# New step orders for an encoder and an attention, and an attention mask tile built behind the first moments

## The diff under test

The strings ORDER and A_ORDER are replaced by others with the same letters in the same numbers, so each stream keeps its own inner order and only the way in which the streams are interleaved changes. In the attention's prologue the write of the diagonal into the mask tile moves from ahead of the first steps to a place behind the first tokens' moments, and with it the wait for the identity and the scales, which stood ahead of the clearing of the mask.

```diff
-ORDER = "jeehemehememhmepmemhemheepheejmeppmememefmepmmfefmjmpjemmfmffefmepemfemfmmpmfmfjjfp"
+ORDER = "hjmemehememehmepmehemheejeepphmejempemjefeepemfmefmfepmfmfmefmmpmmfmmfemfemffjmpjp"
...
-A_ORDER = "qqvqqvwmeswmmsswmswmrsvqvvmermsmsrrsprreeeeeeemesmrrpsemmrsmpsmsprsmresmmmsrrspspeerermemlsprssqqqpxrrpeemresmmrrpsseerleeeememsspeperremrsmsmrpmrrsspreeerermmrmsspemsrsmqrsqrpremesrmrmmsmprsrsmrrrspsrqqsprrqqxppeeeemsmmsprrmsmssmprserepreermrmsmrrpsmrsprseeeerrrreeeememrprssreemmsmsprrrsrperreeepemmssmpsmmpsrrrrpprrpsrsrpxrr"
+A_ORDER = "qqqqvwmmsswmmsswmmssvqmswemsmsveermesvemmssvermmsmsspeereerrmmmsspsrmsmrrsrqspqqxrrppreeeepeemsmmrprsmmrrslsprrrspeerreereeeeremmssmpmmsmsrppsmsremrsrrrpsmrsmsrpsrprleerrreeeeeemmmrspmssqqprspsqqqqxpprereemremsrrsprrerememsrspreeerrerrerermmmpsspmrmrssrmpssmmrssrprmmsmrprsspreemesmsperererrrpreereeerremsmmprrpppsrspsxrrrprr"
...
                         (moments, normalise)[step[1]](R, it)
                         if R is R_AHEAD and step[1] == 0:
+                            v.wait_ge(fixed_in, 32)
+                            nc.vector.tensor_scalar(masks[:, 4 * P:5 * P], ident[:, :], -BIG, None, ALU.mult).then_inc(ready, 1)
+                            v.wait_ge(ready, 2)
                             v.wait_ge(near_hi, 1)
                             nc.vector.tensor_tensor(part_of(wqk_lo)[:, :, :, 0:NEAR], raw_qk[:, :, :, 0:NEAR],
...
-            v.wait_ge(fixed_in, 32)
             nc.vector.memset(masks[:, :], 0.0).then_inc(ready, 1)
             v.wait_ge(ready, 1)
-            nc.vector.tensor_scalar(masks[:, 4 * P:5 * P], ident[:, :], -BIG, None, ALU.mult).then_inc(ready, 1)
-            v.wait_ge(ready, 2)
             steps(R_AHEAD, 0)
```

More of the change, by code:

```diff
@@ L155, in freed @@
         return name, self.reached(it, name, i)
-ORDER = "jeehemehememhmepemhemheepheejmeppmememefmepmmfefmjmpjemmfmffefmepemfemfmmpmfmfjjfp"
+ORDER = "hjmemehememehmepmehemheejeepphmejempemjefeepemfmefmfepmfmfmefmmpmmfmmfemfemffjmpjp"
 JOBS = ("tx", "qk", "v", "max", "maxt", "exp", "nt", "ot", "wo", "ft", "f1", "f2")
@@ L994, in head_slot @@
     return 2 * slot_of(batch, h // 2) + h % 2
-A_ORDER = "qqvqqvwmeswmmsswmswmrsvqvvmermsmsrrsprreeeeeeemesmrrpsemmrsmpsmsprsmresmmmsrrspspeerermemlsprssqqqpxrrpeemresmmrrpsseerleeeememsspeperremrsmsmrpmrrsspreeerermmrmsspemsrsmqrsqrpremesrmrmmsmprsrsmrrrspsrqqsprrqqxppeeeemsmmsprrmsmssmprserepreermrmsmrrpsmrsprseeeerrrreeeememrprssreemmsmsprrrsrperreeepemmssmpsmmpsrrrrpprrpsrsrpxrr"
+A_ORDER = "qqqqvwmmsswmmsswmmssvqmswemsmsveermesvemmssvermmsmsspeereerrmmmsspsrmsmrrsrqspqqxrrppreeeepeemsmmrprsmmrrslsprrrspeerreereeeeeremmssmpmmsmsrppsmsremrsrrrpsmmrsmsrpsrprleerrreeeeeemmmrspmssqqprspsqqqqxpprereemremsrrsprrerememsrspreeerrerrerermmmpsspmrmrssrmpssmmrssrprmmsmrprsspreemesmsperererrrpreereeerremsmmprrpppsrspsxrrrprr"
 ROUTE = ([("r", x) for x in ("stats", "rsqrt", "norm")] + [("r", "gate", i, h) for i, _ in TILES for h in range(4)]
```

## What the kernel has to compute

```python
def layer(h, p):                                   # text encoder, 4 layers, B=8, S=512, D=192, H=12, dk=16
    q, k, v = heads(h @ wq + bq_), heads(h @ wk + bk_), heads(h @ wv + bv_)
    scores = jnp.einsum('bhqd,bhkd->bhqk', q, k) / jnp.sqrt(jnp.float32(dk))
    attn = jax.nn.softmax(scores, axis=-1)
    o = jnp.einsum('bhqk,bhkd->bhqd', attn, v)
    h = _ln(h + o @ wo + bo_, g1_, bn1_)
    ff = jax.nn.relu(h @ w1 + b1_) @ w2 + b2_
    return _ln(h + ff, g2_, bn2_)
...
def _L0_attn_ref(x, W_qkv, scale, W_out, b_out):   # x = layernorm(h), N = 561, H, DH = 12, 64
    dots = jnp.einsum('bhid,bhjd->bhij', q, k) * scale[None, :, None, None]
    dots = jnp.where(jnp.eye(n, dtype=bool)[None, None], MASK_VAL, dots)
    out = jnp.einsum('bhij,bhjd->bhid', _softmax(dots), v)
    return out.transpose(0, 2, 1, 3).reshape(b, n, h * d) @ W_out.T + b_out
...
h = jnp.concatenate([_L0_tok_ref(x, ...), _L0_txt_ref(x_txt, ...)], axis=1)
h = h + _L0_attn_ref(_layernorm(h), ...)
h = h + _L0_ffn_ref(_layernorm(h), ...)
```

## Baseline

| | before |
|---|---|
| median of 3 runs | 3879.96 us (3867.5 to 3884.82) |
| the profiled execution's own time | 3872.15 us |
| span of the profile | 3870.4 us |
| mean granted TensorE clock | 0.962 of full speed |
| TensorE busy | 3522.7 us (91%) |
| VectorE busy | 2421.2 us (63%) |
| ScalarE busy | 2118.1 us (55%) |
| GpSimd busy | 1129.3 us (29%) |

### Profiler output for the unedited kernel

How to read it: one execution, slowest core, us unless ns; L and a number is a source line. 1 busy time by engine, 2 the same in 40 slices (tenths; PEclk the granted TensorE clock), 3 DMA queues, 4 the chain that set the end, 5 groups by cost and what they waited for, 6 DMA issues and landing times. The chain is left out here.

```text
span 3870.4 us, 56739 instructions
## 1 busy us (share of the span) xinstructions
PE 3522.7 (91%) x21536; PEld 2441.4 (63%) x21536; DVE 2421.2 (63%) x4986; ACT 2118.1 (55%) x3283; POOL 1129.3 (29%) x1040
## 2 busy tenths in 40 slices
PE   4899999999999999999999659999999999939998
PEld 3355555555555555555555457887887887729998
DVE  6566665666666666666665265767767767734444
ACT  1545454545555455555554248778778778714333
POOL 6223232323233323332332221121221122134444
PEclk8899999999999999999999869999999999969999
DMA  7332433333343424342432731121111111116663
GB/s 184 94 117 84 119 92 102 99 107 105 90 110 94 119 81 118 92 121 79 115 89 65 231 79 27 35 52 27 48 47 33 43 47 40 32 67 169 172 172 96
DMA packets 240272, 357.28 MB, mean 92 GB/s; under 512 B 43600, under 2 KB 138352, under 8 KB 235904
## 3 DMA queue, kind: packets, MB, share of 16 engines
q1 hardware_dynamic: 216000, 289.50, 26.7%
q0 software_dynamic: 23232, 63.36, 6.2%
q10 hardware_dynamic: 768, 0.79, 0.1%
HBM read 230.97 MB, written 107.36 MB: 87 GB/s over the span
## 5 line engine op out<-in xcount | busy, mean ns | idle before, releaser
L650 DVE TENSOR_REDUCE mx<-ring 128x2 f32<-128x1024 f32 x768 | 920.5, 1222 | 448.5 <-PE ring L407 441.8
L537 ACT ACTIVATE probs<-ring 128x1024 f32<-128x1024 f32 x768 | 766.7, 1024 | 440.1 <-PE ring L420 434.1
L1777 DVE CUSTOM_DVE_ANT_0 a_ring<-a_ring,a_masks 128x561 f32<-128x561 f32 (+1 forms) x480 | 351.7, 755 | 189.3 <-PE a_ring L1427 186.5
L407 PE MATMUL ring<-k_stack,q_stack 48*128 48x512 f32 x1536 | 366.5, 482 | 69.1 <-DVE mx L650 45.2
L420 PE MATMUL ring<-q_stack,k_stack 64*128 64x512 f32 x1536 | 352.3, 477 | 61.5 <-DVE mx L650 39.3
L1482 ACT ACTIVATE a_ring<-a_ring,a_nmx 128x561 f32<-128x561 f32 (+1 forms) x480 | 333.9, 696 | 133.7 <-DVE a_nmx L1777 128.8
L434 PE MATMUL acc<-probs,vals 128*32 128x512 f32 x3072 | 376.2, 608 | 0.6 <-ACT probs L537 0.6
L1307 POOL TENSOR_SCALAR_AFFINE_SELECT a_probs<-a_probs 128x256 f32<-128x256 f32 (+1 forms) x240 | 95.5, 398 | 919.5 <-ACT a_probs L1520 919.5
L407 PEld LDWEIGHTS ring<-k_stack,q_stack 48*128 48x128 f32 x1536 | 146.2, 191 | 286.3 <-DVE mx L650 103.5
L1520 ACT ACTIVATE a_probs<-a_ring 128x561 f32<-128x561 f32 (+1 forms) x480 | 274.0, 636 | 96.2 <-PE a_ring L1427 94.0
L420 PEld LDWEIGHTS ring<-q_stack,k_stack 64*128 64x128 f32 x1536 | 142.1, 189 | 282.7 <-issue 87.4
(11 more groups left out here) (250 smaller groups left out, 7057.1 us busy)
## 6 DMA issues: line engine op xcount, KB each, us to landing
q_stack<-qk_scratch SPq DMA_DIRECT2D x576, 64.0 KB, 2.4
k_stack<-qk_scratch SPq DMA_DIRECT2D x576, 64.0 KB, 2.4
qk_scratch<-qk_hi SPq DMA_DIRECT2D x32, 768.0 KB, 3.6
qk_scratch<-qk_lo SPq DMA_DIRECT2D x32, 768.0 KB, 5.2
a_q_hm<-a_q_hl SPq DMA_DIRECT2D x48, 280.5 KB
a_k_hh<-a_k_hh SPq DMA_DIRECT2D x48, 280.5 KB
tokens<-h_out SPq DMA_DIRECT2D x33, 384.0 KB, 2.9
h_in<-tokens SPq DMA_DIRECT2D x32, 384.0 KB, 4.0
```

The source lines that it names most:

```text
L407: last = nc.tensor.matmul(buf[:, r, :], q_st[s][terms, t, P * i:P * i + P], k_st[s][terms, t, :], start=True, stop=True)
L537: nc.scalar.activation(probs[n % 2][:, pair:pair + 2, x // 2, :], buf[:, :, :], ACT.Exp, scale=DK ** -0.5).then_inc(act, 1)
L650: nc.vector.tensor_reduce(mx[s][:, i, :].rearrange("p (r t) -> p r t", r=2)[:, :, t], buf[:, :, :], AX, ALU.max).then_inc(dve, 1)
L1777: nc.vector.tensor_tensor_reduce(own, own, masks[0:r, 4 * P - P * i:4 * P - P * i + N], -1.0, LARGEST, ALU.add, ALU.min, nmx[0:r, i, h:h + ...
```

## On the chip

Faster: a run takes 3.7% less time than it did.

The changed kernel took 3731.63 us (median of 4 runs, 3729.33 to 3734.66) against 3878.11 us before (4 runs, 3867.5 to 3884.82): a ratio of 0.9625, 95% interval 0.9602 to 0.9649. It is 146 us faster, where 40 us were forecast.

The account below looks back on a forecast made before the run. The prediction took TensorE to set the encoder's pace, with waits for ring buffers that VectorE or ScalarE had yet to empty. 3880 us less 36 (encoder) and 4 (attention's start), 0 for the attention's order, gave 3840 us, range 3800 to 3876.

Parts of the forecast that it names:

- The mechanism: Encoder: TensorE sets the pace, with small waits for ring buffers VectorE or ScalarE must empty, about 3.9 us each 64 us.
- the encoder's term: Encoder's new order: waits of 2.7 instead of 3.9 us, so 1.2 us a half, times 30 full halves: 36 us off.
- The size of the waits that stay: Encoder half in the new order, walked: some 1.7 us in the dense opening, about 1 us behind it.
- The attention's start: Attention's prologue: moments go first if tokens have landed, an estimated 4 us earlier; more if GpSimd's work leaves a gap.
- The attention's own order: Attention's batches: TensorE busy 198.64 of 200 us, so the second order gives or costs only a few us; taken as 0.
- The way to the other side: Encoder: the new opening adds 1 us of waiting per half instead of taking it, about 3908 us; slower given 0.11.

## Looking back

### Why the direction was right and the size wrong

The main cause of the measured gain is the encoder's new order: with it alone the kernel took 3755.94 us instead of 3874.39, ratio 0.9693 (0.9665 to 0.972), some 118 of the 146 us. A half turn of the encoder (a half, for short) fell from 65.0 us to 61.3 us with the same instructions, because TensorE's idle time in it fell from 4.2 to 1.1 us.

**The mechanism was named rightly.** The prediction said that TensorE sets the encoder's pace and loses time in short waits for ring buffers which VectorE and ScalarE still have to empty, and that a better interleaving takes some of them away. The waits from 400 to 2000 us fell from 98 to 33 us. The rows of VectorE show how. Before, three maxima followed each other without a pause three times a half, and TensorE's longest waits (0.85, 0.39, 0.76 and 0.47 us in the half from 1405.61 us) fall beside these runs of three (timeline: start, us, engine, line, idle before):

```profile
1427.18 3.49 DVE L650 TENSOR_REDUCE mx<-ring 128x2 f32<-128x1024 f32 x3 [0.39 <-PE ring L407]
...
1433.69 3.49 DVE L650 TENSOR_REDUCE mx<-ring 128x2 f32<-128x1024 f32 x3
```

In the changed kernel they come singly or in pairs, and VectorE waits for TensorE ahead of most of them:

```profile
1474.02 1.23 DVE L650 TENSOR_REDUCE mx<-ring 128x2 f32<-128x1024 f32 x1 [0.59 <-PE ring L407]
...
1480.18 1.23 DVE L650 TENSOR_REDUCE mx<-ring 128x2 f32<-128x1024 f32 x1 [0.88 <-PE ring L407]
1481.96 1.23 DVE L650 TENSOR_REDUCE mx<-ring 128x2 f32<-128x1024 f32 x1 [0.56 <-PE ring L407]
```

VectorE's work is the same, 42.2 us busy in a half before and 42.5 after; what changed is when it comes. That the maxima's cost mattered is shown by the old order with each row maximum cut to half its columns (0.69 instead of 1.22 us): its half took 63.6 us.

**The step that failed is the encoder's term, 36 us forecast, 114 us measured.** It was put as 1.2 us a half times 30 halves; the ordinary half measured 3.6 us less. Three things were missed.

- The size of the waits that stay. The forecast walked the new order by hand and left 2.7 us of waits in a half: 1.7 us in the dense opening, as before, and 1 us behind it. The trace of the changed kernel shows three waits, 0.19 and 0.18 us in the opening and 0.39 us ahead of the first qk product; all idle time together, the small gaps included, is 1.1 us. The opening's waits did not stay: they fell from 1.4 to 0.4 us, and those behind it from 2.6 to 0.4.
- The sum took the listed waits for all that an order can save. Busy time fell too, from 60.79 to 60.20 us a half, most of it in the max products: 11.02 us before and 10.49 after for the same 48, both at full clock. What shortens them was not tried by itself.
- The granted clock was not in the sum at all. Four halves of the profile before lasted 68.1 us or a little more instead of 65.0, about 13 us together, for the clock fell to half in them (windows of 4 us from the long half that begins at 613.24 us; PE busy, ..., granted clock in the column ahead of the DMA share):

```profile
612.00:616.00 4.00, 2.91 (x19) 1.51 (x17) 2.75 (x8) 3.84 (x5) 2.50 (x2) 1.00 0.54 166
616.00:620.00 4.00, 3.95 (x14) 2.12 (x14) 2.93 (x4) 2.61 (x3) 3.97 (x3) 0.51 0.33 106
620.00:624.00 4.00, 4.00 (x26) 2.31 (x28) 2.45 (x2) 2.19 (x3) 3.14 (x3) 0.63 0.40 92
...
636.00:640.00 4.00, 2.76 (x21) 1.02 (x13) 3.61 (x4) 2.34 (x3) 3.84 (x3) 1.00 0.00 0
640.00:644.00 4.00, 4.00 (x20) 2.21 (x24) 1.51 (x3) 2.91 (x3) 0.44 (x1) 0.57 0.00 0
```

TensorE was busy for 2.91 of 4 us at full clock, and the next 4 us ran at 0.51, which is the 1.2 GHz level of its 2.4; the same again from 636 us, with 2.76 us busy ahead of the fall. An ordinary half of the same profile has the same waits in its opening and kept its clock:

```profile
1404.36:1408.36 4.00, 2.93 (x19) 1.50 (x17) 2.75 (x8) 3.83 (x5) 2.49 (x2) 1.00 0.47 141
1408.36:1412.36 4.00, 3.58 (x22) 2.13 (x22) 3.79 (x5) 2.85 (x3) 3.97 (x3) 1.00 0.32 105
```

So the waits go before the falls but do not settle them; what picks the four halves stays open. With the new order no clock below full was granted from 400 to 1800 us. That fewer waits keep the clock up is argued and not shown: with the old opening ahead of the new rest the opening's waits were there and no half was long. The Trainium skill's page "TensorE: Matmul & The Clock Gate", section "A second HAM failure mode: psum-queue depth-cycling", says that a kernel which cycles through PSUM buffers can idle so often for short moments that its clock swings between the two levels; this trace agrees as far as the four long halves go, with 0.51 behind the opening of one. The time of the old order differs from run to run with the clock. Over 13 runs the kernel before took 3866.9 us at a mean clock of 0.965 to 3899.0 us at 0.952; the changed one stayed within 3729.3 to 3734.7 us over 4, at 0.965 to 0.966.

For the encoder in sum: the 28 halves that follow its start took 115.7 us less together, of which the four long ones are about 13 and 28 times 3.6 us, some 102, nearly all the rest; the start and the last halves give 1.6 us back, which makes 114.1. With the encoder's order alone the encoder ended 119.1 us earlier; the 5 us between the two are one of the last halves, which took 64.4 us with a granted clock of 0.87 in the whole change and 59.6 us in that run.

**The attention's start was given 4 us and brought 15.3** (from the attention's first GpSimd instruction, which marks the encoder's end, to TensorE's first transpose). The prediction named the earlier moments, and also that a gap in GpSimd's work might bring more, but priced only the first. The normalising began 4.3 us earlier after the encoder's end, and the other 11.0 us are that gap. It lasted 16.27 us before because VectorE stood behind GpSimd's clearing and casts: the five GpSimd instructions beside it took 4.77 + 1.89 + 1.49 + 4.49 + 3.43 = 16.1 us. With the mask in its old place, and GpSimd made to wait for the normalising, it took 1.53 us and TensorE's first transpose came 14.6 us after the encoder's end instead of 29.2. The moved mask write reaches nearly the same (13.9 us) by luck of timing: GpSimd's clearing begins 5 us earlier after the encoder's end, its weights have not landed when it is through, and VectorE finishes its 5.26 us in that pause. The Trainium skill's page "SBUF — State Buffer", section "Who interferes with whom", says that VectorE and GpSimd share a pair of ports to the memory which one instruction holds to its end while the other stands still, and counts `tensor_scalar` among the VectorE operations that can ask for it; the runs here agree with 16.27 us beside GpSimd and 1.53 us without it. By itself the move brought the kernel to 0.9974 (0.995 to 0.9998) of the time before.

**The attention's own order was given 0 and brought about 8 us,** read as the difference of that stage, from TensorE's first transpose to the expert blocks' (1210.7 us, against 1219.0 before and 1217.5 to 1219.9 in five other traces with the old attention order, the one with the lower clock left out); the 1217.5 is the run with the mask's move alone, so some 7 to 8 us are the order's. It was not run by itself, so this is a comparison of traces. The forecast took TensorE's busy share, 198.64 of 200 us, to leave nothing to win. Over the stage TensorE was busy 1145.9 us before and 1136.6 after with the same number of products, and idle 73 and 74 us, so the share was no floor: the gain there is shorter busy time and not fewer waits; what shortens it stays open.

**The way to the other side did not come.** The prediction feared that the new opening would add 1 us of waits a half, about 3908 us in all (its own terms, 30 halves and 4 us off at the attention's start, give 3906). With the old order's opening (one max step moved up to make the counts fit) ahead of the new rest, a half took 63.1 us instead of 61.3: the new opening ahead of this rest takes waits away. An opening by itself is no safe gain, though: the same new letters ahead of the old rest met VectorE later with the end of the half before, and had waits of 0.96 and 0.38 us, in a single execution with a granted clock of at most 0.85.

### What to carry to other kernels

Where a few buffers stand between one engine and two that empty them, read the order as a schedule of the emptying engines: a bunch of costly readers makes the pacing engine wait even when the emptying engines have slack on average (VectorE was busy 42 of 65 us), and spreading them between other products won 3.6 of 65 us without a change to any instruction. The sum of the listed waits is no upper bound for such a gain: here 0.6 us a half of shorter busy time came on top, and four halves with a lowered clock, 13 us, were gone. In a prologue look at which engines stand still beside each other: one wait that orders GpSimd behind a short VectorE step cut the stage from 29.2 to 14.6 us, nearly as much as moving the mask step (13.9).

### What was not expected of the hardware

- Five normalising instructions of VectorE took 1.53 us alone and 16.27 us beside GpSimd's clearing and casts, ending only when the casts did.
- In four halves of the kernel before the granted clock fell; in the one shown, to 0.51 and 0.57 in the 4 us behind stretches with 2.91 and 2.76 us of 4 busy, and it was back at 1.00 within 8 us. Each such half cost about 3 us, and other halves with the same waits kept 1.00.
- One execution, of the kernel with the new opening and the old rest of the encoder's order, was granted 0.85 at most in every stretch read from 175 to 3800 us, with TensorE busy 199.26 of 200 us in the attention:

```profile
2800.00:3000.00 200.00, 199.26 (x1288) 160.19 (x1288) 136.52 (x406) 135.74 (x272) 41.85 (x65) 0.85 0.19 46
```

  What set it is open.
